# Attention: the reciprocals of the softmax sums computed on 16 columns, laid out and brought back by DMA, one group later

### What does this kernel compute?

```python
q = (query @ Wq).reshape(b, sq, 32, 32).transpose(0, 2, 1, 3)
k = (key @ Wk).reshape(b, sk, 8, 32).transpose(0, 2, 1, 3)
v = (value @ Wv).reshape(b, sk, 8, 32).transpose(0, 2, 1, 3)
k, v = repeat(k, 4, axis=1), repeat(v, 4, axis=1)
probs = softmax(einsum('bhqd,bhkd->bhqk', q, k) * 32 ** -0.5)
out = einsum('bhqk,bhkd->bhqd', probs, v)
x = x + tanh(g_xattn[1]) * (out.transpose(0, 2, 1, 3).reshape(b, sq, 1024) @ Wo)
```

### What does the change do?

For groups 0 to 13 the sums are read from one row of each band of `p_sum`, and four DMAs lay each row out on 32 partitions of 16 columns. One reciprocal of 128x16 replaces four of 128x128. A DMA writes the result to a scratch tensor in DRAM, and four more bring each head's 512 reciprocals back to the 32 partitions of its band. SyncE issues these nine DMAs a group. Groups 14 and 15 keep the old way.

```diff
@@ sync
+            def sums_in(g):
+                sp.wait_ge(sum_out, g + 1)
+                for h in range(REP):
+                    sp.dma_start(few[h * HD:(h + 1) * HD, 0:FEW],
+                                 p_sum[h * HD:h * HD + 1, :].rearrange("o (i n) -> o i n", n=FEW)).then_inc(few_in, 16)
+
+            def reciprocals_in(g):
+                sp.wait_ge(few_rec, g + 1)
+                if g > 0:
+                    sp.wait_ge(rec_in, 16 * REP * g)
+                    sp.wait_ge(o_mul, g)
+                sp.dma_start(r_scr.rearrange("h (i n) -> (h i) n", n=FEW), few[:, FEW:2 * FEW]).then_inc(few_out, 16)
+                sp.wait_ge(few_out, 16 * (g + 1))
+                for h in range(REP):
+                    sp.dma_start(rec[h * HD:(h + 1) * HD, :], r_scr[h:h + 1, :].to_broadcast([HD, S])).then_inc(rec_in, 16)
...
             for g in range(1, GROUPS):
                 rows_in(g)
+                if g >= 2:
+                    sums_in(g - 2)
                 if g + 2 < GROUPS:
                     sp.wait_ge(st_mm, STEPS * g)
                     queries_in(g + 2)
                     keys_in(g + 2)
+                if g >= 2:
+                    reciprocals_in(g - 2)
@@ gpsimd
-                pool.wait_ge(rec_done, 4 * (g + 1))
+                if g < FEW_GROUPS:
+                    pool.wait_ge(rec_in, 16 * REP * (g + 1))
+                else:
+                    pool.wait_ge(rec_done, 4 * (g - FEW_GROUPS + 1))
                 pool.tensor_tensor(onat, o_raw[g % 2], rec, ALU.mult).then_inc(o_mul, 1)
@@ scalar
             def sums_out(g):
                 act.wait_ge(one_mm, 2 * (g + 1))
-                if g > 0:
-                    act.wait_ge(rec_done, 4 * g)
+                if g > FEW_GROUPS:
+                    act.wait_ge(rec_done, 4 * (g - FEW_GROUPS))
+                elif g > 0:
+                    act.wait_ge(few_in, 16 * REP * g)
@@ vector
+            def invert_few(g):
+                dve.wait_ge(few_in, 16 * REP * (g + 1))
+                if g > 0:
+                    dve.wait_ge(few_out, 16 * g)
+                dve.reciprocal(few[:, FEW:2 * FEW], few[:, 0:FEW]).then_inc(few_rec, 1)
...
-                    if g > 1 and t < STEPS // 2 and t % 4 == 2:
-                        invert(g - 2, t // 4)
+                    if g > 1 and t == FEW_AT:
+                        invert_few(g - 2)
```

More of the change, by code:

```diff
@@ L75 @@
 SUM_OUT_AT = 20
+FEW_AT = 8
+FEW = REP * S // P
+FEW_GROUPS = GROUPS - 2
 O_HI_AT = 28
@@ L148, in build @@
         p_total = sb("p_total", [P, S], F32)
+        few = sb("few", [P, 2 * FEW], F32)
         carrier = sb("carrier", [P, 1], F32)
@@ L218, in build @@
         k_scr = nc.dram_tensor("k_scr", [B, 2, KVD, SC], BF16, kind="Internal").ap()
+        r_scr = nc.dram_tensor("r_scr", [REP, S], F32, kind="Internal").ap()
         q_scr = nc.dram_tensor("q_scr", [KT, B, 2, P, S], BF16, kind="Internal").ap()
@@ L297, in build @@
         rec_done = sem("rec_done")
+        few_in = sem("few_in")
+        few_rec = sem("few_rec")
+        few_out = sem("few_out")
+        rec_in = sem("rec_in")
         o_mul = sem("o_mul")
@@ L1596, in invert @@
                     dve.wait_ge(sum_out, g + 1)
-                    if g > 0:
-                        dve.wait_ge(o_mul, g)
+                    dve.wait_ge(o_mul, g)
                 dve.reciprocal(rec[:, cols], p_sum[:, cols]).then_inc(rec_done, 1)
+            def invert_few(g):
[3 more added lines that the diff above has]
+                dve.reciprocal(few[:, FEW:2 * FEW], few[:, 0:FEW]).then_inc(few_rec, 1)
             def maximum(u):
```

### What did one profiled run look like?

How to read it: one execution, slowest core, us unless ns; L and a number is a source line. 1 busy time by engine, 2 the same in 40 slices (tenths; PEclk the granted TensorE clock), 3 DMA queues, 4 the chain that set the end, 5 groups by cost and what they waited for, 6 DMA issues and landing times.

```text
span 1288.4 us, 17618 instructions
## 1 busy us (share of the span) xinstructions
PE 1243.5 (97%) x6696; PEld 532.5 (41%) x6696; DVE 814.6 (63%) x1433; ACT 487.7 (38%) x853; POOL 680.7 (53%) x300
## 2 busy tenths in 40 slices
PE   7879989999999989999999999999999999999998
PEld 4545544444444422222222222234554444444444
DVE  6677762233345678989998999625555855737632
ACT  3459431011110157777777777762163010010000
POOL 6000997720004268889889888991073553534510
PEclk8989999999999999999999999999999999999999
DMA  8347133200024224545444544431063342533301
GB/s 327 115 137 255 33 115 115 83 16 0 1 64 131 90 66 110 111 90 119 109 106 97 115 109 101 90 75 33 17 214 114 98 148 88 176 112 98 114 6 60
DMA packets 44524, 130.69 MB, mean 101 GB/s; under 512 B 6817, under 2 KB 17057, under 8 KB 40353
## 3 DMA queue, kind: packets, MB, share of 16 engines
q1 hardware_dynamic: 37536, 91.94, 22.1%
q0 software_dynamic: 4608, 33.56, 12.9%
q10 hardware_dynamic: 2304, 4.20, 0.9%
HBM read 85.49 MB, written 10.49 MB: 74 GB/s over the span
## 4 chain that ended last, share of the span: by engine, by line
PE 76%; DVE 16%; ACT 3%; issue 3%; DMA 1%; SPq 1%; POOL 1%; ACTq 0%; POOLq 0%; DVEq 0%
PE bank L624 45%; PE bank L879 9%; DVE mxp L1609 7%; PE bank L911 7%; PE bank L866 6%; PE bank L948 5%; DVE xn L1599 2%; PE bank L699 1%; DVE R L1349 1%; PE bank L711 1%; ACT XTh L1088 1%; DVE stats L1362 1%; DMA b1t<-b_in 1%; DVE XTl L1496 1%; ACT R L1086 1%
## 5 line engine op out<-in xcount | busy, mean ns | idle before, releaser
L1609 DVE TENSOR_REDUCE mxp<-bank 128x1 f32<-128x512 f32 x512 | 320.3, 680 | 59.2 <-PE bank L866 58.9
L1265 ACT ACTIVATE R<-bank 128x512 f32<-128x512 f32 x512 | 273.8, 601 | 114.6 <-PE bank L948 111.6
L624 PE MATMUL bank<-XTh,R 128*128 128x512 bf16 x896 | 277.7, 379 | 0.0
L590 POOL TENSOR_TENSOR R<-R 128x2048 f32<-128x2048 f32 x48 | 218.7, 4558 | 35.5 <-ACT R L1265 29.5
L624 PE MATMUL bank<-R 128*128 128x512 bf16 x960 | 209.2, 379 | 0.0
L624 PE MATMUL bank<-XTl,R 128*128 128x512 bf16 x448 | 169.9, 379 | 0.0
L612 POOL TENSOR_TENSOR R<-stage_pair,R 128x1024 bf16<-128x1024 f32 x32 | 75.0, 2359 | 144.8 <-DVE R L1758 86.5
L624 PEld LDWEIGHTS bank<-R 128*128 128x128 bf16 (+1 forms) x960 | 93.9, 98 | 113.3
L866 PE MATMUL bank<-R 96*128 96x512 bf16 x352 | 134.6, 382 | 4.8 <-DVE mxp L1609 3.0
L879 PE MATMUL bank<-R,stage_c 128*32 128x512 f32 x1024 | 136.4, 604 | 0.5 <-ACT R L1265 0.5
L948 PE MATMUL bank<-R 98*128 98x512 bf16 x352 | 133.9, 380 | 1.9 <-ACT R L1265 1.9
(11 more groups left out here) (194 smaller groups left out, 1598.5 us busy)
## 6 DMA issues: line engine op xcount, KB each, us to landing
stage_pair<-wts_in SPq DMA_DIRECT2D x35, 512.0 KB, 3.6
R<-R POOLq DMA_DIRECT2D x16, 1024.0 KB, 7.0
stage_pair<-R POOLq DMA_DIRECT2D x16, 1024.0 KB, 7.0
stage_pair<-w_in SPq DMA_DIRECT2D x32, 512.0 KB, 3.5
stage_c<-w_in SPq DMA_DIRECT2D x32, 512.0 KB, 3.6
R<-q_scr SPq DMA_DIRECT2D x48, 128.0 KB, 2.4
XTh<-ctx_nat_in SPq DMA_DIRECT2D x11, 512.0 KB, 4.0
XTh<-ctx_t_in SPq DMA_DIRECT2D x9, 512.0 KB, 5.1
```

The lines of the kernel that those rows point to most:

```text
L590: pool.tensor_tensor(PS[(0, 1, 2, 1)[j]], PB[2 * j % 4], PB[2 * j % 4 + 1], ALU.add).then_inc(p_add, 1)
L624: mm = pe.matmul(o, a, m, start=first and a is ah and bs is bh, stop=last and a is al)
L1265: act.activation(PB[kt % 4][:, h * S:(h + 1) * S], bank[t_bank(g, t)][:, :], ACT.Exp, scale=float(HD) ** -0.5).then_inc(exp_done, 1)
L1609: dve.tensor_reduce(mxp[head // REP % 2][:, m, n // 2, n % 2:n % 2 + 1], bank[s_bank(u)][:, :], AX.X, ALU.max).then_inc(s_max, 1)
```

### How fast was the old version?

| | |
|---|---|
| median of 3 runs | 1292.96 us |
| profiled execution | 1290.26 us (span 1288.4 us) |
| PE busy | 1243.5 us (97%) |
| DVE busy | 814.6 us (63%) |
| POOL busy | 680.7 us (53%) |
| ACT busy | 487.7 us (38%) |
| L1609 row maxima | x512, 320.3 us |
| L1599 reciprocals | x64, 59.2 us, 937 ns each |

### What was predicted before the run?

TensorE was taken to set the attention's pace, with VectorE nearly doing so. Twelve groups at 0.85 us gave 10.2 us, group 14 perhaps 0.3, less 0.5 for collisions: 10.0 us gained, 1283.0 us, range 1280.0 to 1288.0.

### Did it help?

About level: a run takes 0.26% less time than it did.

The changed kernel takes 1288.88 us (median of 20 runs) beside 1292.29 us for the kernel before (20 runs); the ratio is 0.9974, with a 95% interval of 0.9962 to 0.9987. That is 3.4 us faster, where 10 us were forecast, and above the range of 1280.0 to 1288.0 us. The profiled execution took 1287.67 us and its span is 1285.7 us (before: 1290.26 and 1288.4 us).

The account below looks back on a forecast made before the run.

Parts of the forecast that it names:

- the pace without reciprocals from group 1: Attention: group 1, without reciprocals, takes 24.77 us and group 2 25.62, so 0.85 of 3.76 us of reciprocals is on the path.
- 12 x 0.85 + 0.3: Attention: twelve full groups gain 0.85 us each, 10.2 us, and group 14, whose maxima end early, perhaps 0.3 us.
- the small reciprocal fits VectorE's idle time: VectorE in the attention: the small reciprocal takes 0.12 to near 0.19 us and fits the 0.36 us idle per block.
- the two round trips by DMA: Attention: each has most of half a group before GpSimd wants the result, so they should be off the path.
- I take off 0.5 for small collisions: Whole forecast: 0.5 us subtracted from the summed gain, leaving 10.0 us.
- The strongest way to the other side: GpSimd's accumulating DMAs: landings 1.5 us later hold up exp, group about 26.1 us, time near 1299 us; slower given 0.04.

### Why was the prediction right in the gain and wrong in what it took off?

The kernel came out 3.4 us faster where 10.0 us were forecast. The main cause of the outcome: with the large reciprocals gone TensorE can run a group in 24.77 us instead of 25.62, but the waits for GpSimd's accumulating DMAs, hidden until then, had too little slack left and took most of the gain. With only half of the columns moved by these DMAs the changed kernel took 1282.69 us (ratio to before 0.9912), while the same cut in the kernel before changed nothing (0.9999). With all bytes moved, the matmul of ones four steps later and a second source buffer for half of the groups, it took 1283.66 us, beside 1291.57 us for the changed kernel as it is on the same chip.

Point by point:

- The forecast took the pace without reciprocals from group 1, which had none yet. That was right. The reciprocals were worth 0.85 us a group and not the 3.76 us that they were busy. Group 2 takes 24.76 us after the change, and the attention of the two kernels freed from the waits is 368.4 and 368.5 us, 10.4 and 10.3 less than before; the prediction's 12 x 0.85 + 0.3 was 10.5 us.
- It held that the small reciprocal fits VectorE's idle time. That was right. It takes 0.24 us, which is more than the 0.12 to 0.19 us forecast and less than the 0.36 us to spare.
- It held that the two round trips by DMA of the sums and reciprocals stay off the path. With half of the accumulating DMAs' bytes, and again with a second source buffer, the kernel reaches the full gain with them in place. But they slow the transfers beside them, which is the next point.
- **The step that failed is the term "I take off 0.5 for small collisions", for which the prediction gave no source.** In the profiled run 3.2 us went missing in groups 2 to 13 (1.4 us in each of two), about 1.1 in group 14, and 3.0 after the attention, 7.3 in all. Two things are in it. The small DMAs lengthened the ordinary landing of a group's first accumulating DMA from 7.0 to 7.6 us; without them the kernel took 1286.22 us (ratio 0.9938, where the changed kernel has 0.9974 and, measured again, 0.9989). And three or four landings of 32 take 8.3 to 9.2 us in every profile with full transfers, the one before too; the slower pace used to hide them.
- What joins the two is a loop. GpSimd's additions and its two accumulating DMAs a group wait for each other through one source buffer. A round of it that starts late took 24.44 us in the kernel before, where a group took 25.62, so that a delay was gone a group later. In the changed kernel it takes 24.8 us, as long as a group. There a delay of some 1.3 us by one long landing lasted from group 4 until the next long landing, in group 7. Without the small DMAs a round takes 24.51 us. With the second source buffer, which opens the loop from group 8 on, the issue came 3.1 and 2.8 us after ScalarE's copy at step 3 in groups 8 and 9, and 1.4 us after it in each group from 10 on.
- The strongest way to the other side, as the prediction put it, was that landings delayed by 1.5 us each would make GpSimd hold up exp and a group take 26.1 us. A group that was hit took 26.2 us, but only two of twelve were (three of twelve when profiled again, of 25.7 to 26.4 us), and the match in length is in part luck: the new DMAs lengthened an ordinary first landing by 0.6 us, the second not at all, and the landing of 8.7 us in group 7 has a counterpart of 9.1 us without them. What held the two groups was TensorE's own matmul of ones at step 18, which waited 0.98 and 1.19 us for the landing; that GpSimd's addition holds up exp showed once that matmul came four steps later. It was treated as all or nothing, 1283 or 1299 us, and the partial case between them was not priced.
- Group 1 of the kernel before could not show the whole load: it has no division yet, which is 1.57 + 1.16 us of GpSimd's time in each later group, and none of the new DMAs.

Much of this could have been read beforehand. In the kernel before, the timeline of GpSimd has the issue of the second accumulating DMA, and the chain of waits the matmuls of step 18, whose first eight belong to the output and the last eight to the sums:

```profile
718.19 0.88 POOL L593 DMA_DIRECT2D stage_pair<-R  x1 [0.30 <-POOL R L590]
```

```profile
727.33 1.85 PE bank L879 x16
```

The sums' eight begin some 0.9 us after the output's. That leaves 727.33 - 718.19 + 0.9 = 10.0 us for a landing. The change takes 0.85 us off a group, between steps 6 and 18 and so inside that stretch, which leaves 9.2 us, still enough for a landing of 8.7. The rest is the delay that the loop keeps: in group 7 of the changed kernel the issue came 2.78 us after ScalarE's copy at step 3, where it was 1.31 in the group of the two rows above. The sums' matmuls could have begun 7.8 us after the issue (646.94 us, when the output's were done, less 639.13), and the landing took 8.74 us. The 24.44 us of a round after a late landing stand in the trace of the kernel before as well, only 0.33 us under the pace that the change was to reach.

The 3.0 us after the attention have two parts. The last matmuls of ones waited 1.11 us for their landing, and the transposes began 4.01 us after the matmuls of ones had, for 2.69 before. Then the granted clock of TensorE fell: 0.83 over the 10 us from 870 us, where it was 1.00 before; eight transposes took 0.87 us more than before and the 48 matmuls behind them 0.82 us more. This is 1.2 GHz for a while, after TensorE had stood still for 1.11 us and again for 0.76 us. The pause of 0.76 us is in the kernel before too, with the clock at 1.00. The Trainium skill, in TensorE: Matmul & The Clock Gate, section "Part 1: The HAM clock gate", says that a gate passes only a part of the clock's pulses according to how busy the engine has been of late; this trace agrees, the clock having fallen where busy time fell from 9.24 to 8.13 of 10 us. Over all profiles, the part after the attention takes 422.4 or 422.5 us, without a dip, in the four where the last sums wait for no landing (the kernel before, with whole and with half transfers, and the two freed kernels). In the four where they wait, 0.68 to 1.11 us, it takes 423.5 to 425.5 us. Three of these have a dip, in this profile at once, in the changed kernel profiled again and in the one without small DMAs some 50 us later (0.83 from 920 to 930 us in both); with the matmul of ones at step 22 alone there is none. So the link from the wait to the dip is likely rather than shown. A similar dip (0.68 from 470 to 475 us, 1.00 before) lies within the 0.55 us lost up to group 1; it is in the traces of the two freed kernels too and absent when the changed kernel was profiled again. None of the instructions that the change adds or takes away has run by then, so I don't count it as an effect of the change.

Left open: why a few landings take 8.3 to 9.2 us, and how the loss divides exactly between them and the small DMAs. By its time, the run without small DMAs puts their share at about half, with an interval too wide to say more, and by its trace most of that is the one long landing in group 13 that it lacks.

### What carries over to other kernels?

When a stage gets faster because one engine is relieved, every transfer that lands within it keeps its length at best: for each such transfer, subtract issue to landing from issue to first use, with its longest landing and not with the median, and compare what is left with the time that the stage is about to lose. Where transfers and additions wait for each other in a loop, compare a round of it that starts late with the new pace too: if a round is no shorter, a single late landing stays for the rest of the stage. A group of the same kernel without the suspected cost is a good measure of what the relief is worth, if what it lacks besides (here a division on GpSimd and the new DMAs) is listed. Where such a wait is found, a second source buffer and a later place for the consumer can give back what it took: here, on the same chip, they turned 0.4 us of gain into 8.3.

### What did the runs show of the hardware?

- The reciprocal of 128x16 takes 0.24 us and that of 128x128 0.94 us: an eighth of the columns takes a quarter of the time.
- An 8 KB write from SBUF to DRAM issued by SyncE while a 1 MB accumulating DMA of GpSimd was under way landed after 6.2 us in the median, and after 2.5 us when the accumulating DMAs moved half as much; the quickest took 1.4 us in both. The Trainium skill, in DMA: Bandwidth & Descriptors, section "Queues, rings and completion order", says that each DMA engine takes the queues with work in turn, a packet at a time, so that transfers of different issuing engines share it. The traces agree in that small and large transfers lengthened each other: the 8 KB write by the above, and the accumulating DMA together with which the four small DMAs of the sums were issued went from 7.0 to 7.6 us. The one beside which the 8 KB write ran stayed at 7.0 us in the median.
- Halving an accumulating DMA from 1 MB to 512 KB took its landing from 7.0 to 4.6 us. As an estimate from these two, on a straight line, 2.2 us of it don't depend on the size.
